# Score stacks of 56 rows in place of 128 in an attention and feed-forward kernel

## The chip, the cores and the metric

One Trainium2 chip, all eight NeuronCores, each with its own two of the 16 batches; nothing passes between cores. The metric is the device time in microseconds of the slowest core. A core has TensorE (PE; its weight loads are listed as PEld), VectorE (DVE), ScalarE (ACT), GpSimd (POOL) and SyncE (SP); SP, ACT and POOL issue DMA transfers.

## The reference, cut to what matters

Per batch (T = S = 256 columns, 16 heads of 8 rows), with `m` the product of the two masks:

```
q = Wq @ layernorm(x) + bq;  k = Wk @ ctx + bk;  v = Wv @ ctx + bv
dot  = m * (q^T k) / sqrt(8) - (1 - m) * 1e6          # per head: 256 x 256
x1   = x + softmax(dot) * m @ v^T
out  = x1 + ffn(layernorm(x1))                        # 8-bit activations, ternary weights
```

## The kernel before

**Scores in bfloat16.** `q` and `k` are float32. Each is split into three bfloat16 parts (high, middle, low: `parts`), and a score is the sum of six products of parts. The six products of a head are stacked along the contracted rows of one matmul: `qstk` and `kstk` hold, for each batch and head, three products of 8 rows (rows 0 to 23), 6 rows that bring the mask (24 to 29), three more products (30 to 53), and in `qstk` two rows with minus the maximum of each query (54, 55: `MAX_ROW`), which in `kstk` meet ones. The stacks have 128 rows. So that the rest adds nothing, `qstk` is cleared to zero (ACT, `clear_queries`, L487 to L491), and `kstk` is set to ones everywhere (batch 0 by DVE, L646; batch 1 by POOL, L386) before the rows are moved in.

**Moving rows.** Each product's 8 rows of a stack are filled by one DMA from `parts` (SP: L291; POOL: L377 to L381, L393, L399), the mask's by one more (SP: L308; POOL: L383, L401). SP's queue also carries the inputs and six cuts of 512 KB of feed-forward weights (`w_raw`), and the maxima (L298, `qstk<-mT`).

**The attention on TensorE.** The work goes by units: four heads of one batch, eight units (0 to 3 are batch 0). For unit u, `scores` (L1033) forms query by key scores, two heads (a pair, four matmuls) at a time; DVE takes the maxima (L716); these are split, transposed on TensorE (`transpose_maxima`, L1068), copied out (L728) and moved into `qstk` by DMA. Then `scores_transposed` (L1055, four matmuls a pair) forms key by query scores with the maxima subtracted, ACT takes exponentials (L545), and `values` (L1083, eight matmuls a pair) multiplies by V and by ones, for the denominators. The first two units of batch 0 and the first of batch 1 contract only 30 rows in `scores` (three products are taken there); all other score matmuls contract 128 (`STACK_ROWS`), after `wait_all_rows`. The transposed scores run three units behind the scores, and `values` one more behind; the loop over `n` (L1149 to L1189) writes the order out by hand. `keep_warm` (L1000 to L1003, L1002) issues matmuls of ones whose results nobody reads: six after each score pair of units 0 to 2, eight before the first transposed scores, 30 before the hidden layer.

**Behind it.** When `values` of unit 3 are done, ACT copies a region (L551), POOL splits it, and DVE gathers (L757), inverts, normalises and quantises batch 0 (up to L834); within this it waits, in its program order, for all `values` of batch 1 (the gather of batch 1, L757 the second time). Then come transposes (L1104), the hidden layer (L1109), a second quantisation and the down projection (L1144), and the final sum (L911), for batch 0 and then for batch 1.

Of the kernel before, what the change touches and what calls it, by code (L numbers as in the profile page):

```python
# [15 lines left out]
F32 = mybir.dt.float32  # L16
BF16 = mybir.dt.bfloat16
ALU = mybir.AluOpType
ACT = mybir.ActivationFunctionType
# [3 lines left out]
P = 128  # L23
HEADS = 16
# [4 lines left out]
EPS = 1e-5  # L29
QB = 127.0  # L30
ROUND = 12582912.0
ONE_ONE = 1.0 + 0x3F80 / 2 ** 23

# [3 lines left out]
FIRST_PRODUCTS = 3  # L39
MASK_ROW = FIRST_PRODUCTS * HD  # L40
MASK_ROWS = 6
FIRST_ROWS = MASK_ROW + MASK_ROWS
MAX_ROW = FIRST_ROWS + (len(QUERY_PARTS) - FIRST_PRODUCTS) * HD
STACK_ROWS = P

TARGET_PARTS = (0, 0, 0, 1, 1, 2)
SOURCE_PARTS = (0, 1, 2, 0, 1, 0)
# [3 lines left out]
ALL_ROWS = (2, 1)  # L51
# [13 lines left out]
def build(nc, x, ctx_in, wqkv_in, columns_in, rows_in, gv_in, wo_in, out):  # L65
    B, C, T = x.shape
# [10 lines left out]
    with ExitStack() as ctx:  # L77
        def sb(name, shape, dt=F32):
            return ctx.enter_context(nc.sbuf_tensor(name, shape, dt))

        def sem(name):
            return ctx.enter_context(nc.semaphore(name))
# [17 lines left out]
        ident = sb("ident", [P, P])  # L100
        identb = sb("identb", [P, P], BF16)
        ones = sb("ones", [P, P])
        half_power = sb("half_power", [P, B])
        minus_round = sb("minus_round", [P, 1])

# [12 lines left out]
        qstk = sb("qstk", [P, B, HEADS, T], BF16)  # L118
        kstk = sb("kstk", [P, B, HEADS, T], BF16)
# [71 lines left out]
        ident_set, ones_set = sem("ident_set"), sem("ones_set")  # L191
        stats_ready, aggr_ready = sem("stats_ready"), sem("aggr_ready")
        m_full_set, m_sum_set = sem("m_full_set"), sem("m_sum_set")
        qstk_set, kstk_set = sem("qstk_set"), [sem(f"kstk_set{b}") for b in range(B)]
        vpad_set = sem("vpad_set")
        qmask_set = sem("qmask_set")
        m_row_set = sem("m_row_set")
# [10 lines left out]
        pool_rows = [sem(f"rows_loaded_by_pool{b}") for b in range(B)]  # L208
# [44 lines left out]
        def row_move(n, b, product):  # L253
            stk, of = (qstk, QUERY_PARTS) if n == "q" else (kstk, KEY_PARTS)
            at = product * HD + (MASK_ROWS if product >= FIRST_PRODUCTS else 0)
            return stk[at:at + HD, b].rearrange("p g t -> p (g t)"), parts[n][:, b, of[product], :]


        def mask_move(n, b):
            stk, i = (qstk, 0) if n == "q" else (kstk, 1)  # L260
            return (stk[MASK_ROW:FIRST_ROWS, b], m_row[i * MASK_ROWS:(i + 1) * MASK_ROWS, b, :].unsqueeze(1)
                    .to_broadcast([MASK_ROWS, HEADS, T]))

        block = ctx.enter_context(nc.Block())

        @block.sync
        def _(sp):
            for b in range(B):
                sp.dma_start(X[:, b], x[b]).then_inc(ld_x[b], 16)
                sp.dma_start(ctxr[:, b], ctx_in[b]).then_inc(ld_ctx[b], 16)  # L270
                if b == 0:
                    sp.dma_start(columns[:, :first_columns], columns_in[:, :first_columns]).then_inc(ld_columns, 16)
            sp.dma_start(columns[:, first_columns:], columns_in[:, first_columns:]).then_inc(ld_other, 16)

            def load_cut(c):
                if c < GV_CUTS:
                    k, n = divmod(c, HID2 // 1024)
                    sp.dma_start(w_raw[:, c], gv_in[:, k, n * 1024:(n + 1) * 1024]).then_inc(ld_cut[c], 16)
                else:
                    n = c - GV_CUTS  # L280
                    sp.dma_start(w_raw[:, c].rearrange("p (h d) -> p h d", d=D),
                                 wo_in[:, n * 4:(n + 1) * 4]).then_inc(ld_cut[c], 16)

            def load_rows(n, b, products, done):
                for product in products:
                    part = (QUERY_PARTS if n == "q" else KEY_PARTS)[product]
                    if part == 2:
                        sp.wait_ge(low_ready[n], b + 1)
                    else:
                        sp.wait_ge(copied[n], 2 * b + part + 1)  # L290
                    sp.dma_start(*row_move(n, b, product)).then_inc(done, 16)  # L291


            def load_maxima(u):
                b, q = divmod(u, SLOTS)
                sp.wait_ge(max_evacuated, u + 1)
                dst = qstk[MAX_ROW:MAX_ROW + 2, b, STRIPS * q:STRIPS * (q + 1), :]
                sp.dma_start(dst.rearrange("p g (k t) -> p (g k) t", k=TB), mT[:, u, :]).then_inc(max_loaded[u], 16)  # L298


            def load_first(b):
                if b == 0:
                    sp.wait_ge(kstk_set[b], 1)
                    load_rows("k", b, (0, 1), first_rows[b])
                sp.wait_ge(qstk_set, b + 1)
                load_rows("q", b, (0, 1, 2) if b else (0, 2), first_rows[b])
                sp.wait_ge(m_row_set, b + 1)
                sp.dma_start(*mask_move("q", b)).then_inc(first_rows[b], 16)  # L308

            load_cut(0)  # L310
            load_cut(1)
            load_first(0)

            load_rows("q", 0, (4, 3, 5), other_rows[0])
            load_cut(2)
            load_cut(3)
            load_first(1)
            load_cut(4)
            load_rows("q", 1, (4, 3, 5), other_rows[1])
            load_cut(5)  # L320
            for u in range(UNITS):
                load_maxima(u)

            for b in range(B):
                sp.wait_ge(f_fin, b + 1)
                sp.dma_start(out[b], fin[:, b, :]).then_inc(stored, 16)
            sp.wait_ge(stored, 16 * B)

        @block.gpsimd
        def _(pool):  # L330
# [7 lines left out]
            nc.gpsimd.memset(ones[:], 1.0).then_inc(ones_set, 1)  # L338
            nc.gpsimd.memset(half_power[:], -0.5).then_inc(half_power_set, 1)
            nc.gpsimd.memset(minus_round[:], -ROUND).then_inc(minus_round_set, 1)  # L340

            link(nc.gpsimd.memset(vpad[:], 0.0))
            for q in range(SLOTS):
# [28 lines left out]
            input_root(0)  # L372
            scale_mask(0)
            cut_mask(0)
            pool.wait_ge(kstk_set[0], 1)
            pool.wait_ge(copied["k"], 1)
            pool.dma_start(*row_move("k", 0, 2)).then_inc(pool_first_rows[0], 16)  # L377
            input_root(1)
            pool.wait_ge(qstk_set, 1)
            pool.wait_ge(copied["q"], 1)  # L380
            pool.dma_start(*row_move("q", 0, 1)).then_inc(pool_first_rows[0], 16)  # L381
            pool.wait_ge(m_row_set, 1)
            pool.dma_start(*mask_move("k", 0)).then_inc(pool_first_rows[0], 16)  # L383
            scale_mask(1)
            cut_mask(1)
            nc.gpsimd.memset(kstk[:, 1].rearrange("p g t -> p (g t)").bitcast(F32), ONE_ONE).then_inc(kstk_set[1], 1)  # L386


            def load_key_rows(b):
                for product in (3, 4, 5):  # L390
                    pool.wait_ge(copied["k"], 2 * (b + 1))
                    pool.wait_ge(low_ready["k"], b + 1)
                    pool.dma_start(*row_move("k", b, product)).then_inc(pool_rows[b], 16)  # L393

            load_key_rows(0)
            pool.wait_ge(kstk_set[1], 1)
            for product in range(FIRST_PRODUCTS):
                pool.wait_ge(copied["k"], 4 if KEY_PARTS[product] else 3)
                pool.dma_start(*row_move("k", 1, product)).then_inc(pool_first_rows[1], 16)  # L399
# [83 lines left out]
        def _(act):  # L483
            act.dma_start(wT[:], wqkv_in).then_inc(ld_w, 16)
            act.dma_start(rows[:], rows_in).then_inc(ld_rows, 16)

            def clear_queries(b):  # L487
                act.wait_ge(ones_set, 1)
                stack = qstk[:, b].rearrange("p g t -> p (g t)").bitcast(F32)
                nc.scalar.activation(stack, ones[:, 0:1].to_broadcast(stack.shape), ACT.Copy,  # L490
                                     scale=0.0).then_inc(qstk_set, 1)  # L491


            def full_mask(b):
                act.wait_ge(ld_rows, 16)
                nc.scalar.activation(m_full[:, b], mask_rows[:, b], ACT.Identity, scale=choice[:, 0:1],
# [25 lines left out]
                nc.scalar.activation(w_ternary[:, c], w_raw[:, c], ACT.Abs,  # L522
                                     accum_out=wsum[:, c:c + 1]).then_inc(cut_summed, 1)

            clear_queries(0)
            full_mask(0)
            copy_parts("k", 0)
            copy_parts("q", 0)
            act.wait_ge(ld_columns, 16)
            evacuate_v(0)  # L530
            full_mask(1)
            clear_queries(1)
            copy_parts("k", 1)
            copy_parts("q", 1)
            for c in range(CUTS):
# [85 lines left out]
        def _(dve):  # L621
# [21 lines left out]
                link(nc.vector.tensor_scalar(w, w, -0.5, 1.5, ALU.mult, ALU.add))  # L643
                link(nc.vector.tensor_tensor(dst, w, y, ALU.mult))

            nc.vector.memset(kstk[:, 0].rearrange("p g t -> p (g t)").bitcast(F32), ONE_ONE).then_inc(kstk_set[0], 1)  # L646


            def moments(b, step):
# [329 lines left out]
        def _(pe):  # L979
# [37 lines left out]

            def wait_all_rows(b):
                pe.wait_ge(other_rows[b], 16 * FIRST_PRODUCTS)
                pe.wait_ge(pool_rows[b], 16 * FIRST_PRODUCTS)  # L1020


            def scores(u, pair):
                b, q = divmod(u, SLOTS)
                height = STACK_ROWS if q >= ALL_ROWS[b] else FIRST_ROWS
                if q == ALL_ROWS[b] and pair == 0:
                    wait_all_rows(b)
                if u:
                    pe.wait_ge(max_ready, 2 * (u - 1) + pair + 1)
                for n in range(2):  # L1030
                    g = STRIPS * q + 2 * pair + n
                    for k in range(TB):
                        last = nc.tensor.matmul(bank(S_BANK + 2 * pair + n, T, k * T),  # L1033
                                                qstk[0:height, b, g, k * P:(k + 1) * P],
                                                kstk[0:height, b, g, :], start=True, stop=True)
                last.then_inc(scored, 1)


            def scores_transposed(u, j):
# [14 lines left out]
                for k in range(TB):  # L1054
                    last = nc.tensor.matmul(bank(st_bank(h), T, k * T),  # L1055
                                            kstk[0:STACK_ROWS, b, g, k * P:(k + 1) * P],
                                            qstk[0:STACK_ROWS, b, g, :], start=True, stop=True)
                last.then_inc(scoredT, 1)
# [90 lines left out]
            for n in range(UNITS + LAG + 1):  # L1149
                if n < UNITS and n % SLOTS == 0:  # L1150
                    b = n // SLOTS
# [101 lines left out]
```

## Time and profile before

| | us |
|---|---|
| median of three runs | 99.22 (98.07 to 99.55) |
| span of the profiled execution, slowest core (core 6) | 95.2 |
| spans of the eight cores | 92.2 to 95.2 |
| PE, DVE, ACT, POOL busy on core 6 | 72.6, 64.5, 45.7, 42.1 |

The profile gives the span, from the first instruction to the last, and not that execution's own time; the median of the runs lies 4.0 us above the span. Times of rows count from the start of the span. In a row of the timeline, `30*128 30x256 bf16` after a matmul says that 30 rows are contracted into 128 columns of the array, with 256 columns of data. PEclk is the granted TensorE clock as a share of 2.4 GHz: 1.00 is 2.4 GHz and 0.50 is 1.2 GHz. Changes of the clock are recorded as events, and a stretch before a core's first event is shown as 1.00, whatever it was.

### The profile page before, as it was taken

The numbers are of one execution on the slowest core, as the hardware profiler recorded it, in microseconds if no ns is written. First come the engines' busy times: TensorE is split into PE (matmuls) and PEld (weight loads), VectorE is DVE, ScalarE is ACT, GpSimd is POOL, SyncE is SP. The second block draws the span as 40 slices with busy tenths as digits, with TensorE's granted clock in tenths as the row PEclk, the third lists the DMA queues.
The fourth block names the chain that finished last, engine by engine and source line by source line (L and its number), as shares of the span: only waits on it lengthen the run. The fifth ranks groups of instructions, "written<-read, shape, count | busy, mean of one in ns | idle before, by whom it ended". The sixth has DMA issues, their size and how long they took to land.

```text
span 95.2 us, 1810 instructions; the slowest of 8 cores (92.2 to 95.2 us)
## 1 busy us (share of the span) xinstructions
PE 72.6 (76%) x477; PEld 41.3 (43%) x478; DVE 64.5 (68%) x159; ACT 45.7 (48%) x81; POOL 42.1 (44%) x64
## 2 busy tenths in 40 slices
PE   0049993079999997299999999999941992999850
PEld 0027670044456574153356443444831461377630
DVE  3649837126652659146549998997999899993930
ACT  0973697900041321387266668995101851790320
POOL 6739989900360000000029963686585693082000
PEclk9999999999999999955599999999999669579999
DMA  0889977999689964100000000000000000000011
GB/s 16 272 201 182 311 85 86 156 293 115 65 137 190 177 139 132 41 0 0 2 0 2 7 2 2 2 7 0 3 0 0 0 0 0 7 0 0 0 55 59
DMA packets 4933, 6.53 MB, mean 69 GB/s; under 512 B 936, under 2 KB 3816, under 8 KB 4924
## 3 DMA queue, kind: packets, MB, share of 16 engines
q1 hardware_dynamic: 4132, 5.38, 26.2%
q0 software_dynamic: 624, 0.83, 6.9%
q10 hardware_dynamic: 168, 0.22, 0.7%
q8 instruction: 4, 0.07, 0.3%
q14 instruction: 5, 0.04, 0.2%
HBM read 4.35 MB, written 0.26 MB: 48 GB/s over the span
## 4 chain that ended last, share of the span: by engine, by line
PE 38%; DMA 20%; DVE 15%; issue 15%; POOL 3%; ACT 3%; SPq 2%; DVEq 1%; POOLq 0%; ACTq 0%
PE ps L1033 11%; PE ps L1002 10%; DMA qstk<-m_row 8%; DMA qstk<-mT 7%; PE ps L1055 6%; DMA columns<-in_columns 5%; PE ps L1083 5%; PE ps L1109 3%; DVE den_swapped L769 2%; DVE num L780 2%; ACT probs L545 1%; PE ps L1144 1%; DVE stats L786 1%; DVE hr L911 1%; POOL root L435 1%
## 5 line engine op out<-in xcount | busy, mean ns | idle before, releaser
L716 DVE TENSOR_REDUCE mneg<-ps 128x4 f32<-128x1024 f32 x16 | 19.5, 1219 | 15.1 <-PE ps L1033 15.1
L1002 PE MATMUL ps<-ones 128*128 128x256 bf16 x134 | 22.8, 333 | 0.0
L545 ACT ACTIVATE probs<-ps 128x512 f32<-128x512 f32 x32 | 17.3, 596 | 6.3 <-PE ps L1055 6.2
L1002 PEld LDWEIGHTS ps<-ones 128*128 128x128 bf16 x134 | 15.0, 117 | 7.2 <-issue 3.5
L1033 PE MATMUL ps<-kstk,qstk 128*128 128x256 bf16 (+1 forms) x64 | 13.3, 350 | 4.6 <-DMA qstk<-m_row 4.6
L409 POOL TENSOR_SCALAR w_raw<-w_raw,winv 128x1024 f32<-128x1024 f32 x6 | 6.8, 1138 | 21.6 <-DVE winv L743 21.6
L522 ACT ACTIVATE w_ternary<-w_raw 128x1024 bf16<-128x1024 f32 x6 | 6.3, 1050 | 14.6 <-DMA w_raw<-in_gv 10.5
L1055 PE MATMUL ps<-qstk,kstk 128*128 128x256 bf16 x64 | 11.0, 296 | 2.6 <-DMA qstk<-mT 2.4
L1033 PEld LDWEIGHTS ps<-kstk,qstk 128*128 128x128 bf16 (+1 forms) x64 | 6.7, 119 | 10.0 <-issue 8.1
L1083 PE MATMUL ps<-probs,vpad 128*32 128x256 f32 x128 | 11.0, 405 | 0.0
L1055 PEld LDWEIGHTS ps<-qstk,kstk 128*128 128x128 bf16 x64 | 5.4, 101 | 7.7 <-issue 6.9
L1109 PE MATMUL ps<-w_ternary,hT 128*128 128x512 bf16 x15 | 5.3, 515 | 1.5 <-ACT hT L568 1.5
L985 PE MATMUL ps<-ctxr,wT 128*128 128x256 f32 x4 | 2.3, 666 | 4.8 <-DMA ctxr<-in_context 4.8
L1083 PEld LDWEIGHTS ps<-probs,vpad 128*32 128x32 f32 x128 | 3.1, 110 | 4.0 <-issue 3.6
L412 POOL TENSOR_SCALAR w_ternary<-w_raw 128x1024 bf16<-128x1024 f32 x4 | 4.2, 1046 | 0.6 <-POOL w_raw L409 0.6
L454 POOL TENSOR_TENSOR wu<-gated,value_copy 128x512 f32<-128x512 f32 x2 | 2.5, 1270 | 3.3 <-DVE uinv L882 3.1
L568 ACT ACTIVATE hT<-ps 128x256 bf16<-128x256 bf16 x2 | 0.8, 383 | 6.6 <-PE ps L1104 6.6
L490 ACT ACTIVATE qstk<-ones 128x2048 f32<-128x2048 f32 x2 | 3.8, 1900 | 0.0
L393 POOL DMA_DIRECT2D kstk<-parts_k x6 | 3.6, 603 | 0.0
L769 DVE RECIPROCAL den_swapped<-den 128x256 f32<-128x256 f32 x2 | 3.5, 1752 | 0.1
L575 ACT ACTIVATE th<-ps,gate_scale 128x512 f32<-128x512 f32 x4 | 2.7, 688 | 1.7 <-PE ps L1109 1.7
L401 POOL DMA_DIRECT2D kstk<-m_row x1 | 0.6, 607 | 6.3 <-DVE m_row L697 6.3
(127 smaller groups left out, 117.2 us busy)
## 6 DMA issues: line engine op xcount, KB each, us to landing
w_raw<-in_gv SPq DMA_DIRECT2D x4, 512.0 KB, 10.4
w_raw<-in_wo SPq DMA_DIRECT2D x2, 512.0 KB, 11.7
qstk<-parts_q SPq DMA_DIRECT2D x11, 64.0 KB
kstk<-parts_k POOLq DMA_DIRECT2D x10, 64.0 KB, 9.2
X<-in_x SPq DMA_DIRECT2D x2, 128.0 KB, 3.9
ctxr<-in_context SPq DMA_DIRECT2D x2, 128.0 KB, 4.0
columns<-in_columns SPq DMA_DIRECT2D x1, 256.0 KB, 5.1
y<-hr SPq DMA_DIRECT2D x2, 128.0 KB, 1.8
```

Of the source, the lines that this page charges most:

```text
L409: rounded = nc.gpsimd.tensor_scalar(w, w, winv[:, n:n + 1], ROUND, ALU.mult, ALU.add)
L412: nc.gpsimd.tensor_scalar(w_ternary[:, c], w, 1.0, -ROUND, ALU.mult, ALU.add).then_inc(cut_rounded, 1)
L490: nc.scalar.activation(stack, ones[:, 0:1].to_broadcast(stack.shape), ACT.Copy, scale=0.0).then_inc(qstk_set, 1)
L522: nc.scalar.activation(w_ternary[:, c], w_raw[:, c], ACT.Abs, accum_out=wsum[:, c:c + 1]).then_inc(cut_summed, 1)
L545: nc.scalar.activation(probs[:, u % 3, j:j + heads], ps[:, st_bank(h):st_bank(h) + heads], ACT.Exp).then_inc(exp_ready, heads)
L716: nc.vector.tensor_reduce(mneg[:, u, n * pair:n * (pair + 1)], src.rearrange("p h (k s) -> p (h k) s", k=TB), AX.X, ALU.max, negate=True). ...
L769: done["inverse", b] = mark(nc.vector.reciprocal(den_swapped[:, b], den_own[:, b]))
L1002: nc.tensor.matmul(bank(where, T), ones[:].bitcast(BF16)[:, 0:P], ones[:].bitcast(BF16), start=True, stop=True)
L1033: last = nc.tensor.matmul(bank(S_BANK + 2 * pair + n, T, k * T), qstk[0:height, b, g, k * P:(k + 1) * P], kstk[0:height, b, g, :], start=T ...
L1055: last = nc.tensor.matmul(bank(st_bank(h), T, k * T), kstk[0:STACK_ROWS, b, g, k * P:(k + 1) * P], qstk[0:STACK_ROWS, b, g, :], start=True ...
L1083: last = nc.tensor.matmul(region(b, q // 2)[32 * j:32 * j + 32], vblocks[:, b, k, q, 32 * j:32 * j + 32], probs[:, u % 3, j, k * T:(k + 1) ...
L1109: last = nc.tensor.matmul(bank(where), hT[:, b, k, :], wgvT[:, k, at:at + HALF], start=(k == 0), stop=(k == KCH - 1))
```

## The change

The stacks keep only the rows that are used: `STACK_ROWS` is 56. The clearing by ACT, DVE and POOL, and the waits for it, are gone. The two rows of ones in `kstk` are filled from a small tile `one_rows` by one DMA per batch on POOL's queue, after the batch's three late key products; `wait_all_rows` waits for it too. `scores` contracts 54 rows (without the two rows of the maxima) where it contracted 128, and `scores_transposed` 56.

```diff
-STACK_ROWS = P
+STACK_ROWS = MAX_ROW + 2
...
+        one_rows = sb("one_rows", [2, T], BF16)
...
+        def one_rows_move(b):
+            return (kstk[MAX_ROW:STACK_ROWS, b], one_rows[:].unsqueeze(1).to_broadcast([2, HEADS, T]))
...
             def load_first(b):
                 if b == 0:
-                    sp.wait_ge(kstk_set[b], 1)
                     load_rows("k", b, (0, 1), first_rows[b])
-                sp.wait_ge(qstk_set, b + 1)
...
+            nc.gpsimd.memset(one_rows[:], 1.0).then_inc(one_rows_set, 1)
...
-            pool.wait_ge(kstk_set[0], 1)
...
-            pool.wait_ge(qstk_set, 1)
...
-            nc.gpsimd.memset(kstk[:, 1].rearrange("p g t -> p (g t)").bitcast(F32), ONE_ONE).then_inc(kstk_set[1], 1)
...
                     pool.dma_start(*row_move("k", b, product)).then_inc(pool_rows[b], 16)
+                pool.wait_ge(one_rows_set, 1)
+                pool.dma_start(*one_rows_move(b)).then_inc(pool_rows[b], 16)
...
             load_key_rows(0)
-            pool.wait_ge(kstk_set[1], 1)
...
-            clear_queries(0)
             full_mask(0)
...
             full_mask(1)
-            clear_queries(1)
...
-            nc.vector.memset(kstk[:, 0].rearrange("p g t -> p (g t)").bitcast(F32), ONE_ONE).then_inc(kstk_set[0], 1)
...
-                pe.wait_ge(pool_rows[b], 16 * FIRST_PRODUCTS)
+                pe.wait_ge(pool_rows[b], 16 * (FIRST_PRODUCTS + 1))
...
-                height = STACK_ROWS if q >= ALL_ROWS[b] else FIRST_ROWS
+                height = MAX_ROW if q >= ALL_ROWS[b] else FIRST_ROWS
```

## Rows read from the trace of the kernel before

**Rows 1.** Page, the span in 40 slices: granted TensorE clock in tenths of 2.4 GHz.
```profile
PEclk9999999999999999955599999999999669579999
```

**Rows 2.** Chain that ended last, in order of time: start us, us, what.
```profile
11.57 7.91 DMA qstk<-m_row
...
22.13 0.96 PE ps L1033 x4
23.09 1.39 PE ps L1002 x6
...
30.63 0.87 PE ps L1033 x4
...
33.16 6.68 DMA qstk<-mT
...
44.91 0.85 PE ps L1033 x4
45.77 1.01 PE ps L1083 x8
...
51.69 0.54 PE ps L1033 x4
52.23 0.44 PE ps L1055 x4
52.67 0.57 PE ps L1083 x8
```

**Rows 3.** Timeline, 0 to 26 us: start, us, engine, line, [idle before].
```profile
3.54 1.91 ACT L490 ACTIVATE qstk<-ones 128x2048 f32<-128x2048 f32 x1
...
4.17 0.43 DVE L652 BATCH_NORM_STATS2 stats<-X 128x6 f32<-128x256 f32 x1 [0.85 <-DMA X<-in_x]
...
13.85 1.79 POOL L386 MEMSET kstk<- 128x2048 f32 x1
...
25.47 0.61 POOL L401 DMA_DIRECT2D kstk<-m_row  x1 [6.29 <-DVE m_row L697]
```

**Rows 4.** The tile kstk: its transfers, from issue to landing.
```profile
DMA to landing us min/median/max: 5.6/8.9/12.4
```

**Rows 5.** Windows, core 2: stretch, length, PE busy (matmuls), PEclk, DMA share, GB/s.
```profile
20.00:30.00 10.00, 10.00 (x42) 0.50 1.06 172
...
49.00:57.00 8.00, 7.76 (x79) 1.00 0.01 3
```

**Rows 6.** Groups of PE matmuls by shape, core 6, 20 to 30 us.
```profile
L1002 PE MATMUL ps<-ones 128*128 128x256 bf16 x23 | 5.6, 416 | 0.0
L1033 PE MATMUL ps<-kstk,qstk 30*128 30x256 bf16 x16 | 4.1, 408 | 4.6 <-DMA qstk<-m_row 4.6
```

**Rows 7.** The same groups, core 6, 43.8 to 47.1 us.
```profile
L1055 PE MATMUL ps<-qstk,kstk 128*128 128x256 bf16 x6 | 1.7, 400 | 0.2 <-ACT probs L545 0.2
L1083 PE MATMUL ps<-probs,vpad 128*32 128x256 f32 x8 | 1.1, 635 | 0.0
L1033 PE MATMUL ps<-kstk,qstk 128*128 128x256 bf16 x4 | 1.1, 421 | 0.0
```

**Rows 8.** Timeline, 33 to 73 us.
```profile
34.37 0.83 PE L1002 MATMUL ps<-ones 128*128 128x256 bf16 x6
...
39.97 0.68 PE L1055 MATMUL ps<-qstk,kstk 128*128 128x256 bf16 x4 [2.37 <-DMA qstk<-mT]
...
58.21 0.39 ACT L551 ACTIVATE first_region<-ps 128x256 f32<-128x256 f32 x1
...
64.64 2.20 PE L1083 MATMUL ps<-probs,vpad 128*32 128x256 f32 x24
...
66.77 3.45 PE L1002 MATMUL ps<-ones 128*128 128x256 bf16 x30
...
68.00 0.47 DVE L757 SCALAR_TENSOR_TENSOR den_swapped<-ps,columns,den 128x256 f32<-128x256 f32 x1
...
72.56 0.27 PE L1104 MATMUL ps<-identb,hq 128*128 128x128 bf16 x2 [2.35 <-DVE hq L834]
```

More of the change, by code:

```diff
@@ L31 @@
 ROUND = 12582912.0
-ONE_ONE = 1.0 + 0x3F80 / 2 ** 23
 QUERY_PARTS = (0, 0, 1, 1, 0, 2)
@@ L193, in build @@
         m_full_set, m_sum_set = sem("m_full_set"), sem("m_sum_set")
-        qstk_set, kstk_set = sem("qstk_set"), [sem(f"kstk_set{b}") for b in range(B)]
+        one_rows_set = sem("one_rows_set")
         vpad_set = sem("vpad_set")
@@ L485, in _ @@
             act.dma_start(rows[:], rows_in).then_inc(ld_rows, 16)
[L487 to L491, printed above, removed]
             def full_mask(b):
```

## The prediction

> **What bounds the kernel now.** I read the page first, for the clock, then the chain of waits, the early timeline, and last the windows and the groups of matmuls by shape.
>
> The chain is to be read as three things in turn. Until 19.5 us it is transfers: `qstk<-m_row` takes 7.91 us from its issue at 11.57 [rows 2], and the first scores wait for it. From there to about 58 us it is TensorE, with one gap: the first maxima's load takes 6.68 us, and the first transposed scores wait 2.37 us for it, until 39.97 [rows 2, 8]. TensorE was thus out of work at 39.97 - 2.37 = 37.60. From 58.21 on it is ScalarE's copy, then DVE's long sequence on batch 0, while the values of batch 1 run on TensorE until 64.64 + 2.20 = 66.84; DVE gathers them at 68.00, and the hidden layer's transposes start at 72.56 [rows 8].
>
> The clock decides what the TensorE part costs. A half unit (scores, transposed scores and values of one pair) takes 0.54 + 0.44 + 0.57 = 1.55 us in the full clock [rows 2]. In the low one, scores take 0.85, values 1.01, and the transposed scores, the same four matmuls, 0.85; each change of shape adds about 0.1 (0.96 for four 30-row matmuls between keep-warms, 0.87 for four of 128) [rows 2]. That is 2.81, or 1.81 times as much. On core 6 the clock is low from 40.5 to 47.6 (three slices of 2.38 us) [rows 1]. Before its first event the page shows 9 for core 6, but six keep-warms at 23.09 take 1.39 us, as at 1.2 GHz, and at 34.37 they take 0.83 with the last one's tail [rows 2, 8]: the clock was low at first and full by 34.4. Core 2 has its events earlier, and there the clock is 0.50 from 20 to 30 us [rows 5].
>
> **What lets the clock rise.** Core 2 was busy for 10.00 of these 10.00 us and got 0.50 all the same [rows 5]; so did four more cores (1, 4, 5, 7), busy for 8.7 to 10.0. What TensorE did then is in the groups: of 39 bfloat16 matmuls 16 contract 30 rows [rows 6]. The clock rose twice: between 30.63, where the first scores with 128 rows come, and 34.37; and near 47, after a stretch in which every matmul contracts 128 [rows 2, 7, 8]. That second stretch was no busier than the one that stayed low. So matmuls with few rows seem to count for less. After the change no score matmul has 128 rows: they have 54 or 56, nearer to 30 than to 128, and they take 0.85 + 0.85 of each 2.81 us of a half unit, where the 30-row ones took 0.96 of each 0.96 + 1.39 in the stretch that stayed low [rows 2]. I therefore expect 1.2 GHz from the first scores until the values are done and the 30 keep-warms run, on every core.
>
> The Trainium skill ("TensorE: Matmul & The Clock Gate", sections "Part 1: The HAM clock gate" and "Why this matters for your kernels") sets the clock by how busy TensorE has been and advises keeping it busy without a break. By that rule the clock would come back as before and the sum would stay at 99; core 2's rows do not agree.
>
> **The change part by part.**
>
> *Clearing removed: nothing.* DVE still waits for x after its clearing (0.85 idle before L652), and ACT's first clearing ends long before the mask's rows go out at 11.57 [rows 2, 3]. The second ones (ACT; POOL, 1.79 at 13.85 [rows 3]) serve batch 1, whose first scores come after 39.97. If the cover of the first were gone, it would cost at most its 1.91 [rows 3].
>
> *POOL's moves earlier.* The late key rows go out at 13.85 instead of 13.85 + 1.79 = 15.64. They share the DMA engines with `qstk<-m_row`, in flight until 19.5, so three of them at 0.61 could delay it by up to 1.8, or fill idle engine time and bring the maxima's load forward, by at most the 2.37 that is waited there. I take 0.
>
> *Ones moved.* Two more issues on POOL at 0.61 (the mask's move is the nearest row); batch 1's next moves still go 1.2 earlier, and POOL waits 6.29 for `m_row` behind them [rows 3]. Queued behind the first are batch 1's key rows; nobody waits for those before 40. Issued by 15.7, and landing even after the slowest 12.4 us of such a transfer [rows 4], at 28.1, the ones are there before unit 2's scores at 30.63. 0, with 2 us to spare.
>
> *Fewer rows.* Matmuls of 30 and of 128 rows differ little by their own length (408 against 416 ns) [rows 6], so 54 and 56 cost the same: 0. Beside keep-warms of 128 rows each change of height costs the 0.1 of above: 0.3 until unit 3.
>
> *The clock stays low*, on core 6:
> - From 34.37 to 37.60 TensorE has 3.23 us of work at the full clock. At 1.81 times that, 5.85, from 34.37 + 0.3 + some 0.7 for the time between the rise and 34.37 (an estimate), it ends at 41.2. The wait of 2.37 is eaten and the transposed scores start 1.2 late.
> - From 39.97 to 47.2 the clock was low already, except in the first four matmuls (0.68, now 0.85 and a change): +0.3. From 47.2 to 58.2 TensorE is busy nearly throughout, say 10.5 us of half units: 10.5 x 0.81 = +8.5.
> - From 58.2 to 66.84: six pairs with transposed scores and values, 0.44 + 0.57 + 0.1 = 1.11 before and 0.85 + 0.1 + 1.01 = 1.96 now, +0.85 each, and two of values alone at +0.44: +6.0.
> - Values then end at 66.84 + 1.2 + 8.8 + 6.0 = 82.8. DVE reached the second gather 1.2 after that; it now sits waiting, and starts 0.2 after: 83.0. The transposes come 72.56 - 68.00 = 4.56 later, at 87.6, 15.0 later than before. The 30 keep-warms take 3.45 at full clock and 5 x 1.39 = 7.0 at low, so they end between 86.3 and 89.8; I take a rise on the way, so that they are hidden; at worst +2.2.
> - The rest, 95.2 - 72.56 = 22.6, is DVE's and ACT's and stays. The low stretches in it (the 6s and the 5 near 74 and 82 [rows 1]) may fall away, as TensorE is idle for less time before the hidden layer: at most -2, an estimate.
>
> Sum: 87.6 + 22.6 = 110.2 of span. The profile does not give its execution's time; with the 4.0 by which the median lies above the span it comes to 114.2. Its own range is 111 to 118: less the 2 of the tail and the 1.2, or plus 1.8 + 2.2.
>
> **The rivals.**
> - *The clock returns part way*, because 56 rows count well enough in some denser stretch, say when scores are done and only transposed scores and values are left. That saves up to the last 6.0: 108. Should it return after about one more low stretch as long as that of 40.5 to 47.6, 7.1 x 0.81/1.81 = 3.2 is lost beyond the 1.5 of the first steps: 104. Against it: half units have more time in short matmuls than the stretch that stayed low. 0.08.
> - *The clock rises as before* (the rule of the page, or 54 rows counting like 128): not slower. Everything else sums to about nothing: 99, 98 to 100. For it: the trace has no matmul of 54 rows; changes of height, and not the rows, might have held the clock down from 20 to 30. Against it: 43.8 to 47.1 has changes of shape too [rows 7] and rose. It decides if the granted clock is 1.00 by 50 us. 0.11.
> - *Faster*: the same, and POOL's earlier moves drain the queues sooner, so that the 2.37 before 39.97 goes: 96.8. Against it: the maxima queue behind 512 KB weight cuts on SP's queue, which the change doesn't touch. 0.05.
> - That the change doesn't do what it says: clearing costs nothing now, so removing it can't show, whatever else comes.
>
> **How the numbers follow.** The low clock throughout has 0.76, and 114.2 is its time. The range of 104 to 118 adds the partial return and leaves out the two cases near 99 and the far end. Two per cent, 2 us, is about what a measurement of this kernel can tell from none: faster 0.05, same 0.11, slower 0.84.
>
> **What would show it.** Right: granted clock 0.50 from 20 to beyond 80 us on all cores; first transposed scores at 41 to 42 with no wait for the maxima's load; half units near 2.8; DVE waiting for values at the second gather; an end of values near 83. Wrong: a clock of 1.00 between 45 and 60, or half units of 1.55. If scores of 54 rows take another length than 213 to 230 ns apart in low clock, the sum is wrong by that.

## The result and the profile after

The change made the kernel slower. The median of four executions is 113.45 us (112.15 to 114.90), against 99.05 for the kernel before beside it: a ratio of 1.146, with an interval of 1.131 to 1.161. (Ratios with an interval compare undisturbed executions alone; some runs further down had too few of them and have no ratio, and the times given are medians of all executions.) The profiled execution took 112.15 us, with spans of 105.3 to 110.2. The code is shorter now, so lines have moved: scores are L1024, transposed scores L1046, values L1074, keep-warms L993, maxima transposes L1059, the exponentials L537, the region's copy L543, the gather L748 and the hidden layer's transposes L1095.

The page of the kernel after, slowest core (core 7): span, busy time, and the granted clock in 40 slices of 2.76 us.

```profile
span 110.2 us, 1804 instructions; the slowest of 8 cores (105.3 to 110.2 us)
...
PE 87.4 (79%) x478; PEld 44.8 (41%) x478; DVE 62.6 (57%) x158; ACT 42.5 (39%) x79; POOL 40.9 (37%) x66
...
PEclk9999999755555555555555555555555999999998
```

TensorE issues the matmuls that it issued before, and is busy for 87.4 us with them instead of 72.6; DVE, ACT and POOL are busy for less than before. In the clock line 5s stand in one block of 23 slices, from 22 us to 85, where [rows 1] has three of them in a row.

The chain that ended last, kernel after: start us, us, what.

```profile
13.20 8.34 DMA qstk<-m_row
...
35.31 9.04 DMA qstk<-mT
...
54.62 0.96 PE ps L1024 x4
55.58 0.85 PE ps L1046 x4
56.43 1.01 PE ps L1074 x8
...
69.01 0.96 PE ps L1046 x4
69.97 1.01 PE ps L1074 x8
...
81.90 2.80 PE ps L1074 x24
```

A half unit takes 0.96 + 0.85 + 1.01 = 2.82 us where the chain before had 1.55 [rows 2]. The shape of the chain is the same: the two transfers, then TensorE to the end of the values. Most of the added time is in this third part. The two cores differ in the second as well: on core 7 the maxima's load takes 9.04 us, and [rows 2] has 6.68 on core 6.

Windows of core 2, kernel after: stretch, length, busy time (and count) of PE, PEld, DVE, ACT and POOL, granted clock, DMA share, GB/s.

```profile
20.00:30.00 10.00, 9.82 (x40) 5.11 (x41) 5.80 (x8) 1.78 (x3) 2.96 (x5) 0.51 0.90 161
33.00:45.00 12.00, 12.00 (x52) 6.21 (x49) 6.08 (x15) 3.89 (x8) 0.00 (x0) 0.50 0.25 58
49.00:57.00 8.00, 8.00 (x49) 3.85 (x46) 3.45 (x12) 3.17 (x6) 4.30 (x5) 0.50 0.00 1
65.00:80.00 15.00, 15.00 (x98) 5.11 (x98) 9.52 (x25) 9.08 (x18) 6.53 (x9) 0.50 0.01 2
```

From 49 to 57 us this core had 79 matmuls at 1.00 before [rows 5] and has 49 at 0.50 now, though TensorE is busy for 8.00 of 8.00 us. No engine and no transfer makes it wait there: the same work takes longer.

The timeline of core 6, the core of [rows 8], kernel after: start, us, engine, line, [idle before].

```profile
40.74 1.03 PE L1046 MATMUL ps<-qstk,kstk 56*128 56x256 bf16 x4
...
67.31 0.39 ACT L543 ACTIVATE first_region<-ps 128x256 f32<-128x256 f32 x1 [0.38 <-PE ps L1074]
...
68.16 1.08 PE L1074 MATMUL ps<-probs,vpad 128*32 128x256 f32 x8
...
78.03 2.29 PE L1074 MATMUL ps<-probs,vpad 128*32 128x256 f32 x24
...
80.43 0.48 DVE L748 SCALAR_TENSOR_TENSOR den_swapped<-ps,columns,den 128x256 f32<-128x256 f32 x1 [1.72 <-PE ps L1074]
...
85.02 0.27 PE L1095 MATMUL ps<-identb,hq 128*128 128x128 bf16 x2 [1.32 <-DVE hq L825]
```

On this core the wait of 2.37 us for the first maxima is gone (40.74, no idle time before it), and in its place DVE waits 1.72 us for the last values at its second gather, which it used to reach late.

### The profile page after: what moved, and what is told of

Read it like the earlier page. It is cut to its first block, busy times and chain, and to the rows that moved or that the text cites. A ratio compares the mean times of both kernels' runs of the same rounds, so it can differ in the third digit from the quotient of the medians.

```text
span 110.2 us, 1804 instructions; the slowest of 8 cores (105.3 to 110.2 us)
## 1 busy us (share of the span) xinstructions
PE 87.4 (79%) x478; PEld 44.8 (41%) x478; DVE 62.6 (57%) x158; ACT 42.5 (39%) x79; POOL 40.9 (37%) x66
## 4 chain that ended last, share of the span: by engine, by line
PE 48%; DMA 19%; issue 13%; DVE 10%; SPq 3%; ACT 2%; POOL 1%; DVEq 1%; ACTq 0%; POOLq 0%
PE ps L1074 14%; PE ps L1046 13%; PE ps L1024 11%; DMA qstk<-mT 8%; DMA qstk<-m_row 8%; PE ps L993 5%; DMA X<-in_x 4%; SPq L295 2%; PE ps L1135 1%; PE ps L1086 1%; DVE hr L902 1%; POOL root L436 1%; PE ps L987 1%; PE ps L988 1%; ACT th L567 1%
## 5 line engine op out<-in xcount | busy, mean ns | idle before, releaser
L537 ACT ACTIVATE probs<-ps 128x512 f32<-128x512 f32 x32 | 17.4, 594 | 17.2 <-PE ps L1046 17.2
L993 PE MATMUL ps<-ones 128*128 128x256 bf16 x134 | 22.9, 334 | 0.0
L1024 PE MATMUL ps<-kstk,qstk 54*128 54x256 bf16 (+1 forms) x64 | 16.3, 410 | 4.8 <-DMA qstk<-m_row 4.8
L1046 PE MATMUL ps<-qstk,kstk 56*128 56x256 bf16 x64 | 16.7, 410 | 1.5 <-DMA qstk<-mT 1.3
L993 PEld LDWEIGHTS ps<-ones 128*128 128x128 bf16 x134 | 14.7, 115 | 7.4 <-issue 3.4
L1074 PE MATMUL ps<-probs,vpad 128*32 128x256 f32 x128 | 16.9, 633 | 0.0
L1024 PEld LDWEIGHTS ps<-kstk,qstk 54*128 54x128 bf16 (+1 forms) x64 | 7.0, 128 | 13.6 <-issue 11.2
L1046 PEld LDWEIGHTS ps<-qstk,kstk 56*128 56x128 bf16 x64 | 7.3, 130 | 11.4 <-issue 8.9
L1074 PEld LDWEIGHTS ps<-probs,vpad 128*32 128x32 f32 x128 | 3.8, 143 | 6.5 <-issue 6.5
L421 POOL TENSOR_SCALAR den<-first_region,columns 128x256 f32<-128x256 f32 x2 | 1.0, 479 | 12.6 <-ACT first_region L543 12.6
L1100 PE MATMUL ps<-w_ternary,hT 128*128 128x512 bf16 x16 | 3.8, 378 | 1.2 <-ACT hT L560 1.2
L976 PE MATMUL ps<-xl,wT 128*128 128x256 f32 x4 | 2.3, 666 | 2.3 <-DVE xl L656 2.3
L719 DVE COPY mT<-ps 16x128 bf16<-16x128 bf16 x8 | 1.7, 209 | 3.8 <-PE ps L1059 3.8
L643 DVE BATCH_NORM_STATS2 stats<-X 128x6 f32<-128x256 f32 x2 | 0.8, 420 | 5.1 <-DMA X<-in_x 5.1
```

Of the source, the lines that this page charges most:

```text
L537: nc.scalar.activation(probs[:, u % 3, j:j + heads], ps[:, st_bank(h):st_bank(h) + heads], ACT.Exp).then_inc(exp_ready, heads)
L976: nc.tensor.matmul(bank(PROJECT_BANK[n], T), wT[:, "qkv".index(n)], src[:, b], start=True, stop=True).then_inc(projected[n], 1)
L993: nc.tensor.matmul(bank(where, T), ones[:].bitcast(BF16)[:, 0:P], ones[:].bitcast(BF16), start=True, stop=True)
L1046: last = nc.tensor.matmul(bank(st_bank(h), T, k * T), kstk[0:STACK_ROWS, b, g, k * P:(k + 1) * P], qstk[0:STACK_ROWS, b, g, :], start=True ...
L1074: last = nc.tensor.matmul(region(b, q // 2)[32 * j:32 * j + 32], vblocks[:, b, k, q, 32 * j:32 * j + 32], probs[:, u % 3, j, k * T:(k + 1) ...
L1100: last = nc.tensor.matmul(bank(where), hT[:, b, k, :], wgvT[:, k, at:at + HALF], start=(k == 0), stop=(k == KCH - 1))
```

## The experiments

The theory is that the granted clock of TensorE depends on how many rows its matmuls contract, not on its busy time alone. The rivals: the moved ones and waits cost the time; changes of height (the number of contracted rows) between neighbouring matmuls hold the clock down; only the busy time counts. The table gives all runs; the rows are those contracted by scores and by transposed scores. "Back" is when the clock was granted 1.00 after the low stretch that begins, or goes on, at about 40 us: the first and the last of the eight cores of the profiled execution.

| run | rows | us | kernel before | ratio (interval) | back, us |
|---|---|---|---|---|---|
| kernel before | 128, 128 | 99.05 | | | 44.8 to 48.6 |
| after | 54, 56 | 113.45 | 99.05 | 1.146 (1.131 to 1.161) | 77.1 to 85.4 |
| rows_only | 54, 56 | 112.38 | 97.95 | 1.147 (1.140 to 1.154) | 79.7 to 83.0 |
| ones_moved | 128, 128 | 99.35 | 97.95 | 1.013 (1.004 to 1.022) | 45.0 to 49.5 |
| rows_96 | 96, 96 | 100.59 | 97.95 | 1.025 (1.019 to 1.032) | 46.8 to 57.3 |
| rows_80 | 80, 80 | 109.70 | 98.56 | none | 55.5 to 83.3 |
| rows_mixed | 128, 56 | 106.62 | 98.87 | none | 53.0 to 79.8 |
| warm_56 | 128, 128 | 103.28 | 98.56 | none | 47.1 to 50.5 |
| burst | 54, 56 | 113.95 | 97.95 | 1.166 (1.158 to 1.173) | |
| burst_fill | 54, 56 | 106.29 | 98.56 | none | |
| bridge | 128, 128 | 97.31 | 98.56 | none | |
| bridge_5 | 128, 128 | 96.89 | 98.87 | none | |

The 98.87 is a median of eleven executions of the kernel before, one of which took 294.15 us; without that one it is 98.81.

**The heights alone** (rows_only): the kernel before, clearing and all, with

```diff
-                height = STACK_ROWS if q >= ALL_ROWS[b] else FIRST_ROWS
+                height = MAX_ROW if q >= ALL_ROWS[b] else FIRST_ROWS
...
-                                            kstk[0:STACK_ROWS, b, g, k * P:(k + 1) * P],
-                                            qstk[0:STACK_ROWS, b, g, :], start=True, stop=True)
+                                            kstk[0:MAX_ROW + 2, b, g, k * P:(k + 1) * P],
+                                            qstk[0:MAX_ROW + 2, b, g, :], start=True, stop=True)
```

> The kernel before with one part of the change alone: scores contract 54 rows and transposed scores 56; stacks of 128 rows, all clearing and no moves of ones. Theory (the few rows keep the clock low): the whole loss is here, 113 us (111 to 115), granted clock 0.50 from the first scores to the end of the values. Rival (the loss comes from what else the change does: the moves of ones, the later waits on them, POOL's earlier transfers): about 99 us, clock 1.00 from some 47 us on as before.

The ratio of 1.147 is that of the whole change. Page, granted clock, slowest core:

```profile
PEclk9999997555555555555555555555559998558999
```

It is the block of 5s of the kernel after. Five cores had one high stretch, from 32 to 34 us until 39 to 41, and then 0.50 to about 80 like the rest. The heights in two places of the code thus make a loss as large as the whole one; no instruction was added or taken away.

**Everything but the heights** (ones_moved): the ones come by DMA into stacks that are still cleared, and the scores wait for them.

```diff
+                pool.wait_ge(one_rows_set, 1)
+                pool.wait_ge(kstk_set[b], 1)
+                pool.dma_start(*one_rows_move(b)).then_inc(pool_rows[b], 16)
...
-                pe.wait_ge(pool_rows[b], 16 * FIRST_PRODUCTS)
+                pe.wait_ge(pool_rows[b], 16 * (FIRST_PRODUCTS + 1))
```

> The kernel before with the other half: the two rows of ones are moved by one DMA per batch on POOL's queue and waited for, while the stacks stay at 128 rows, cleared, and the matmuls contract 128. Theory (few rows keep the clock low): 99 us as before, within 1 us. Rival (moves and waits make the loss): above 105 us.

It costs 1.3% (0.4 to 2.2%), a small part of the 14.6%, so the moved ones can't be the cause of the loss. The clock keeps its old pattern, page of the slowest core:

```profile
PEclk9999999655555999555599999999999759669999
```

**Other heights** (rows_96, rows_80): the same two places, with 96 and with 80.

> The kernel before with 96 rows contracted in all its score matmuls that had 128. Theory (rows count in proportion): 96 is nearer to 128, the clock comes back, perhaps a little later than in the kernel before: 99 to 103 us. Rival (anything short of the full 128 rows counts like few): 113 us. A second rival, that only matmuls that fit into half the array's rows count less, gives 99 us here too.

> The kernel before with 80 rows contracted in all its score matmuls that had 128. Theory (rows count in proportion; 96 rows gave 100.6 with the clock back later on several cores): later still, or not at all on some core, 103 to 113 us. Rival (only matmuls that fit into half of the array's rows count less): 99 us.

Page of the slowest core, rows_96 and then rows_80:

```profile
PEclk9999999955555799655555599999999759999998
```

```profile
PEclk9999998555555555555555555555556999999997
```

With 96 rows the clock comes back up to 12 us later than on the same core with 128, with 80 rows up to 36 us later. Both kernels change height exactly as often as rows_only does, beside keep-warms and values of 128 rows, so changes of height are not the cause. Nor is busy time: core 4 of rows_80 was busy throughout (windows view, columns as above).

```profile
49.00:57.00 8.00, 8.00 (x49) 3.78 (x48) 4.68 (x10) 3.07 (x6) 6.45 (x6) 0.50 0.01 3
```

It is no step between full-height and short matmuls either: 128, 96, 80 and 54 to 56 rows give four different times.

**One of the two kinds** (rows_mixed): only the transposed scores contract 56 rows.

> The kernel before, in which only the 64 transposed-score matmuls contract 56 rows; the 64 score matmuls and everything else contract 128, and no clearing is left out. Theory that the contracted rows count in proportion: the two kinds alternate, their mean is (128 + 56) / 2 = 92 rows, which stands between the runs with 80 rows (109.7 us) and 96 rows (100.6 us), by a straight line 102.9 us; the range is 100 to 106, and the clock returns on all cores, between 47 and 60 us. Rival, that a matmul of few rows does not count at all: half the stream is as good as idle, and the time is that of 54 and 56 rows in both kinds, 111 to 114 us. Second rival, that the full-height scores alone are enough: 98 to 99.5 us.

The median of 106.62 us stands between the runs with 96 and with 80 rows, as the theory has it, but above the 102.9 of the straight line and just beyond its range of 106. The clock, expected back between 47 and 60 us, came back between 53.0 and 64.1 on seven cores, and on core 2 at 79.8; that core has the longest span of the profiled execution, and this is its clock:

```profile
PEclk9999999555559985555555555555558999999997
```

So the order by rows holds and the straight line doesn't. Both rivals, 98 to 99.5 and 111 to 114, are outside the executions (102.96 to 107.91).

**Short keep-warms** (warm_56): the kernel before, in which only the dummy matmuls are short.

```diff
-                    nc.tensor.matmul(bank(where, T), ones[:].bitcast(BF16)[:, 0:P], ones[:].bitcast(BF16), start=True,
+                    nc.tensor.matmul(bank(where, T), ones[0:56].bitcast(BF16)[:, 0:P], ones[0:56].bitcast(BF16), start=True,
```

> The kernel before with one edit that touches no result: its keep-warm matmuls contract 56 rows of the ones, not 128; same count, same columns, same busy time. All score matmuls keep their 128 rows. Theory (rows decide, not busy time): the clock no longer rises near 33 us, rises near 47 with the 128-row scores as before, and once it falls in the hidden layer at about 74 us the keep-warms there do not bring it back: 101 to 104 us, with 0.50 from 74 us to the end on most cores. Rival (a busy TensorE is enough): 98 to 99 us, the clock as before.

The median is within the expected range, the executions (99.69 to 104.17) are all above those of the kernel before beside them (97.09 to 99.35), and the pattern is not wholly the expected one. On no core did the clock rise near 33 us, where it had risen before between keep-warms of 128 rows: six keep-warms at 34.87 on core 2 still take 1.46 us. The first event on every core is a rise between 47.1 and 50.5, when the stream is full-height scores and values. It then fell between 71.0 and 74.6 and rose again on every core. Five cores fell once more between 81.3 and 83.2; four of them rose by 85.4, and only the slowest, core 3, stayed at 0.50 to its end, which had been expected of most. Its page shows 9 ahead of the first event, as the page does whatever the clock was:

```profile
PEclk9999999999999999999999999999755975555555
```

On this core the 30 keep-warms ahead of the down projection, all of 56 rows and one right behind the other, took 6.58 us at 0.50 without a rise (timeline):

```profile
85.08 6.58 PE L1002 MATMUL ps<-ones 56*128 56x256 bf16 x30
```

The height doesn't change within this group, so changes of height can't be what held the clock down there. On cores 2 and 7 the clock did rise in the first microsecond of this group, right behind hidden-layer matmuls of 128 rows.

**A burst ahead of the transposed scores** (burst): the kernel after, with 28 full-height dummy matmuls between the last transpose of the first maxima and the first transposed scores.

```diff
                         transpose_maxima(n - 1)
+                        keep_warm(28, ST_BANK)
```

> The changed kernel with 28 more keep-warm matmuls of 128 rows between the last transpose of maxima of unit 2 and the first transposed scores. Theory (few rows cannot raise the clock, but do not pull a full clock down): the burst costs 3 to 6 us, raises the clock near 45 us, and it stays at 1.00 to the end of the values: half units of 1.55 us again, 100 to 104 us. Rival (matmuls of 56 rows let a full clock fall): 113 plus the burst, 114 to 118 us.

The expectation of 100 to 104 us missed: 113.95, the rival's time or just under it. The clock did rise, at 42.3 to 45.4 us on seven cores, but all seven lost it again between 49.1 and 52.2. Core 4 had it from 33.4 and kept it to 91.4: its span was 92.6, and the other seven had 108.2 to 111.7. Windows of core 4 and of core 0:

```profile
33.00:49.00 16.00, 15.16 (x129) 9.70 (x128) 9.90 (x26) 7.57 (x15) 0.48 (x1) 0.99 0.24 50
49.00:57.00 8.00, 7.88 (x87) 3.88 (x78) 7.76 (x15) 5.68 (x12) 5.98 (x6) 1.00 0.00 1
57.00:65.00 8.00, 7.93 (x87) 3.45 (x87) 6.95 (x17) 7.29 (x15) 5.25 (x8) 1.00 0.01 3
...
42.00:49.00 7.00, 6.20 (x54) 4.29 (x56) 2.75 (x7) 3.38 (x8) 0.00 (x0) 0.98 0.01 2
52.00:65.00 13.00, 13.00 (x74) 6.44 (x75) 6.19 (x14) 4.34 (x8) 6.46 (x6) 0.50 0.01 2
```

Core 4 from 49 to 65 has the same stream of 54 and 56 rows that raised the clock on no core of the kernel after, and here the clock stayed at 1.00 in it. Core 0 was idle for 0.80 of its high 7 us; most of that is the wait for the maxima of unit 3, timeline:

```profile
47.69 0.22 PE L1059 MATMUL ps<-identb,m 128*16 128x128 bf16 x1 [0.75 <-DVE m L715]
```

Core 4 has the same wait of 0.75 us, and this run doesn't show why it kept the clock, nor that the wait made the others lose it.

**The burst, and that wait filled** (burst_fill): eight more dummy matmuls in the place of the wait.

```diff
+                        pe.wait_ge(v_padded, TB * B)
+                        keep_warm(8, O_BANKS[0][0])
                         transpose_maxima(n - 1)
```

> The changed kernel with 28 keep-warms of 128 rows ahead of the first transposed scores, as in burst, and 8 more where TensorE waited 1.02 us for VectorE ahead of the transpose of unit 3's maxima. In burst seven cores lost the clock in just that stretch and one, which kept it, had a span of 92.6. Theory (56 rows hold a full clock where TensorE does not wait): most cores keep 1.00 from some 43 us to the end of the values, 99 to 104 us. Rival (few rows let it fall in any case, core 4 was chance): 113 to 115 us.

Its four executions took 102.49, 103.14, 109.45 and 114.94 us; the median of 106.29 is above the expected 99 to 104, and below the rival's range. In the profiled one (109.45) seven cores held 1.00 from their rise until 74.8 us or later, with spans of 91.8 to 98.2. Core 5 lost it at 45.2 and ran to 107.9. Windows of core 2 and of core 5, and the timeline of core 5 ahead of the fall:

```profile
46.00:62.00 16.00, 15.80 (x163) 7.73 (x160) 14.09 (x31) 12.22 (x24) 10.09 (x11) 1.00 0.02 3
...
46.00:62.00 16.00, 16.00 (x91) 7.73 (x91) 6.73 (x18) 5.43 (x10) 6.44 (x6) 0.50 0.01 2
...
40.84 0.59 PE L1046 MATMUL ps<-qstk,kstk 56*128 56x256 bf16 x4 [1.30 <-DMA qstk<-mT]
41.37 1.04 PE L1024 MATMUL ps<-kstk,qstk 30*128 30x256 bf16 x8
43.90 0.86 PE L1046 MATMUL ps<-qstk,kstk 56*128 56x256 bf16 x4 [1.49 <-ACT probs L537]
```

The two cores run one program over 16 us, 163 matmuls against 91. The one that fell had two waits and eight matmuls of 30 rows just ahead. Short matmuls thus can keep a full clock that is there, on seven cores of eight here, but on core 5 they didn't bring it back before 82.8 us, and the slowest core decides the time.

**The same filling in the kernel before** (bridge, bridge_5): 20 dummy matmuls after the transposes of the first maxima, and the eight of above.

> The kernel before with 20 more keep-warms in its wait for the first maxima's load and 8 ahead of the transpose of unit 3's maxima. Theory (the clock falls at 40 us because TensorE waits there, and costs the 7 us at 1.2 GHz that follow): it stays at 1.00 from 34 us on, the values end about 3 us earlier, 95 to 97 us. Rival (it falls in the first transposed unit anyway, or the other engines bound that stretch): 98 to 100 us.

> The kernel before with the 28 extra dummy matmuls of the run bridge, timed in more rounds beside the kernel before. Theory: TensorE keeps 1.00 through the stretch after the first maxima that the kernel before begins at 0.50, so the values end about 2 us earlier, as in that run (63.6 to 66.5 us, against 65.3 to 67.5): ratio to the kernel before 0.97 to 0.99. Rival: the earlier end of the values is taken back by a core that drops to 0.50 in some executions: ratio 0.99 to 1.01.

Windows of core 2, and the page's clock of the slowest core (core 6), run bridge:

```profile
33.00:39.00 6.00, 5.01 (x43) 3.73 (x40) 2.76 (x6) 1.53 (x4) 0.00 (x0) 1.00 0.54 108
39.00:49.00 10.00, 9.33 (x90) 5.67 (x90) 6.46 (x17) 6.89 (x13) 1.83 (x2) 1.00 0.01 2
...
PEclk9999999999999999995799999999999579589998
```

On seven cores the low stretch between 40 and 48 us is gone: 1.00 from their rise at 32.0 to 34.9 until 69.5 to 72.5. Core 6 still fell, from 43.0 to 46.4. The medians, 97.31 and 96.89 us, are 1.3% and 2.0% under those of the kernel before beside them (98.56 and 98.87); 97.31 lies between the 95 to 97 that was expected of bridge and its rival's 98 to 100. The executions overlap (95.86 to 100.70 in the first series, the kernel before 97.09 to 99.35), the shortest of the second series are nearly equal (96.37 and 96.53), and in the profiled execution of bridge_5 four cores still fell between 42 and 44 us. So the filling is shown to remove the low stretch on most cores, and a gain in time is not shown.

## Why the prediction was right, and where it was off

The forecast was 114.2 us (104 to 118) and the result is 113.45.

- **Cause.** Rows decide: this was read from 30-row matmuls on busy cores at 0.50 [rows 5, 6], and rows_only shows it, with rows_96, rows_80 and rows_mixed for the order. The rival that the clock rises as before, and its version with changes of height, fall with them. So does the partial return: on every core of the kernel after the clock came back only behind the last transposed scores (core 0 had them done by 75.8 us and rose at 77.1). The Trainium skill ("TensorE: Matmul & The Clock Gate", section "Part 1: The HAM clock gate") sets the clock by recent busy time; here 8.00 busy us of 8.00 have 0.50 in the kernel after, and the runs don't bear that out for matmuls of few rows.
- **Length of short matmuls.** Nothing, as forecast: four of them take 0.85 at 1.2 GHz with 56 rows as with 128 [rows 2]. The Trainium skill (the same page, section "Why this matters for your kernels") says that a single matmul of 32 contracted rows takes the same time as one of 128; the trace agrees, with 0.85 for 56 rows.
- **Half units.** Forecast 2.81, measured 2.82.
- **Clearing, moved ones, POOL's moves.** Forecast 0. ones_moved found 1.3% for the moved ones and their waits, on stacks still cleared. Leaving the clearing out was not run by itself; that all three together change little fits the ratios of rows_only and of the change, 1.147 and 1.146. On core 7 the ones were issued first at 17.62, later than the forecast 15.7, and landed after 12.1 us at the latest, at 29.7, ahead of unit 2's scores at 32.68 (transfers of L395):

```profile
L395 POOL DMA_DIRECT2D kstk<-one_rows x2: 599/603/607, 17.6 to 29.9; - x2
...
DMA to landing us min/median/max: 9.9/11.0/12.1
```

- **The steps on core 6**, against its own times before [rows 8]: first transposed scores 40.74 (+0.77, forecast +1.2); ACT's first copy 67.31 (+9.10, forecast +10.0); values done at 80.32 (+13.48, forecast +16.0); transposes 85.02 (+12.46, forecast +15.0); the rest 22.7 (forecast 22.6).
- **The term that was mis-sized** is the last of TensorE's. (The half units ahead of it, from the first values to the first copy, grew from 12.51 to 20.49 us: +7.98, forecast +8.5.) The step "six pairs with transposed scores and values ... +0.85 each, and two of values alone at +0.44: +6.0" was 13.01 - 8.63 = +4.38. The forecast counted six steps of a pair, and five lie in this stretch: from the values at 68.16 to those at 78.03, 1.97 each against 1.14 before, +4.2 in all. The first pair's values began 0.85 after the copy against 0.73: +0.1. The last 24 matmuls, which hold the values alone, cost +0.09 (2.29 against 2.20 [rows 8]) where the forecast had 2 x 0.44: on core 6 the clock rose at 79.6, when only values were left. On core 7, at 0.50 throughout, they took 2.80.
- **Not on every core.** Core 0 rose at 32.7 and held 1.00 until 43.0, in a stretch with short matmuls. After that it was at 0.50 until 77.1. Its span is the shortest, 105.3.
- **The span came out at the forecast 110.2 by two errors of opposite sign, which is luck.** Core 6 needed 107.7, 2.5 less. The slowest core is core 7, and its transposes came at 89.4 where 87.6 was forecast. Its first scores began at 21.77 us, 1.3 later than before (the eight cores lie between 19.4 and 21.8, before between 18.4 and 21.3), and it did wait for the first maxima, 1.29 us until 44.48, which the forecast had "eaten": their load took 9.04 us there. Six of the eight cores had no such wait. From its transposes to the end it took 20.8 us, 1.9 less than before, in a clock of 1.00 from 85.4 on; that is the -2 that the forecast had named and not taken. Whether the earlier moves on POOL have a part in the late start and the long load wasn't tested.
- **The 4.0 us above the span** was a difference between a median and another execution. The profiled execution after took 112.15 us for its span of 110.2: 1.95. The rest of the 113.45 is that other executions were longer, by 1.3 at the median.

## What to carry to other kernels

A matmul of fewer contracted rows takes no less time and can cost the full clock: before cutting rows of zeros or of ones away, look at the granted clock in stretches where few rows are contracted and TensorE is busy. Where few rows can't be avoided, dummy matmuls should have the full 128 rows, and the short waits behind them want filling, since short matmuls can hold a full clock that they don't bring back; here this helped most cores, and two of four executions still took 109.45 and 114.94 us. In a program on eight cores, one core that loses the clock sets the time, so look at every core's clock and not at the mean.

## What was not expected of the hardware

- The loss grows with the rows taken away, and not in a straight line: at 96 rows 2.5%, at 80 rows 109.70 against 98.56 us, at 54 and 56 14.7%. The rows beyond 56 hold zeros in `qstk` and add nothing to the result; for the clock they counted all the same.
- The stream of 54 and 56 rows raised the clock on no core of the kernel after between 46 and 77 us, yet held 1.00 on eight cores of the runs burst and burst_fill, at 163 matmuls in 16 us on core 2 of burst_fill.
- In the profiled execution of bridge_5 the granted clock was 0.81 on cores 0 to 3 in stretches of 3.4 to 5.1 us, near 40, 64 and 88 us, on two or all four of these cores at a time; no other profiled execution here shows that level. What brought it on was not tested.
- Taking ACT's first clearing away moved a table load. It used to run ahead of the clearing (at 2.27 us on core 7), while the mask's rows were on their way; now it comes after the wait for them (timeline of core 7, kernel after), and its 1.28 us stand ahead of the mask's first operation. POOL waited 0.31 us for that, and the chain doesn't pass through it.

```profile
5.57 1.28 ACT L490 ACT_TABLE_LOAD   x1 [5.57 <-DMA rows<-in_rows]
```
